# Cross-attention and mixture of experts: two-part fp32 scores in row halves, experts on sorted tokens, loops written out

### What is the reference?

```python
# layer 0 attention: K and V are the same product
Q = _split(q @ Wq.T, 16); K = _split(k @ Wq.T, 16); V = _split(v @ Wq.T, 16)   # k = v = context
scores = jnp.einsum('bhqd,bhkd->bhqk', Q, K) / jnp.sqrt(d_k)
out = jnp.einsum('bhqk,bhkd->bhqd', jax.nn.softmax(scores, axis=-1), V)
...
# layer 0 feed-forward: each token uses its two best experts of eight
top_vals, idx = jax.lax.top_k(softmax(xt @ gate_w.T), 2)
xs = xt[:, None, :] * weights[:, :, None]
for e in range(8):
    mask = (idx == e)
    h = silu(xs @ w1[e].T + b1[e]); x2 = h @ w2[e].T + b2[e]; x3 = xs @ w3[e].T + b3[e]
    y = y + sum(x2 * x3 * mask[:, :, None], axis=1)
z = (silu(xt @ sw1.T) * (xt @ sw2.T)) @ sw3.T
...
# layer 1: attention with separate Wq, Wk, Wv and biases; feed-forward: all 8 experts with gate weights
out = sum_e weights[..., e] * ((silu(x @ Wg[e]) * (x @ Wu[e])) @ Wd[e])
```

### Which lines change?

Keys and queries are kept in two fp32r parts, and three products of parts are stacked (48 rows). Two heads lie in one tile, one in partitions 0 to 63, one in 64 to 127. The runs of both go to neighbouring banks, two slots of two banks in all, and VectorE reduces 1,024 columns of two heads at once; the last 66 columns of four query blocks go into one slot. Keys, then values, then queries are projected. In layer 0 the values are made from the keys' parts, with a 0/1 matrix that places them. For the routed experts each token is scaled and written by an indirect DMA to its two places in a list sorted by expert, padded to 128 rows per expert; 40 tiles of 128 rows are computed, each with the weights whose number is loaded into a register; results are fetched back by indirect DMA in the next stage and added. All hardware loops are written out.

```diff
-PARTS = 3
-PAIRS = [(0, 0), (0, 1), (1, 0), (1, 1), (0, 2), (2, 0)]
-STACK = HD * len(PAIRS)
+PARTS = 2
+STACK = HD * len(PASSES)
 SHIFT = 2
-
-CUT = -(-NKEY // len(KCH))
-RUNS = [(k0, min(CUT, NKEY - k0)) for k0 in range(0, NKEY, CUT)]
-NRUN = len(RUNS)
-MAXES = TT * G * NRUN
+DUO = 2
+DUOS = G // DUO
+HALF = P // DUO
+DEPTH = HALF + STACK + SHIFT
+
+NRUN = NKEY // BANK
+REST = NKEY - NRUN * BANK + (NKEY - NRUN * BANK) % 2
+QUERY_BLOCKS = TT * DUOS
+BATCH = 4
+NRS = 2
+SLOTS_OF = BATCH * NRUN + 1
+MAXES = QUERY_BLOCKS // BATCH * SLOTS_OF
 SLOTS = KT * G
 RING = 3
+
+SLOTS_PER_TOKEN = 2
+ROUTED_TILES = NT * SLOTS_PER_TOKEN + E
+FAR = 1e6
...
-            LOADS = (2 * len(PAIRS) + 1) * 16
+            LOADS = (2 * len(PASSES) * DUO + 1) * 16
 
             def __init__(self, st, l, r):
-                self.keys = sb(st, f"a{l}_kst{r}", [STACK + SHIFT, G, NKEY], BF16)
-                self.queries = sb(st, f"a{l}_qst{r}", [STACK + SHIFT, G, S], BF16)
+                self.keys = sb(st, f"a{l}_kst{r}", [DEPTH, DUOS, NKEY], F32R)
+                self.queries = sb(st, f"a{l}_qst{r}", [DEPTH, DUOS, S], F32R)
                 self.values = sb(st, f"a{l}_va{r}", [P, KT, G, VW])
                 self.loaded, self.l = sem(f"a{l}_loaded{r}"), l
 
             def load(self, sp, u):
-                for s, (kpart, qpart) in enumerate(PAIRS):
-                    at = slice(s * HD, (s + 1) * HD)
-                    for dst, src in ((self.keys, kparts[self.l][kpart]), (self.queries, qparts[self.l][qpart])):
-                        sp.dma_start(dst[at], one(src, u).rearrange("o (j d) n -> d (o j) n", d=HD)).then_inc(self.loaded, 16)
+                for s, (kpart, qpart) in enumerate(PASSES):
+                    for x in range(DUO):
+                        at = slice(x * HALF + s * HD, x * HALF + (s + 1) * HD)
+                        for dst, src in ((self.keys, kparts[self.l][kpart]), (self.queries, qparts[self.l][qpart])):
+                            duos = one(src, u).rearrange("o (j x d) n -> x d (o j) n", x=DUO, d=HD)
+                            sp.dma_start(plain(dst[at]), duos[x]).then_inc(self.loaded, 16)
                 sp.dma_start(self.values[:].rearrange("p t j d -> p (t j d)"),
                              one(vals[self.l], u).rearrange("o p n -> p (o n)")).then_inc(self.loaded, 16)
+
+            def ones(self, eng, done):
+
+                for at in (HALF - 32, P - 32):
+                    eng.memset(plain(self.keys[at:min(at + 32, DEPTH)]), 1.0).then_inc(done, 1)
 
         class Projections:
...
+                        def keys_as_values(dst, k0, kn):
+
+                            terms = [(half, part) for half in range(C) for part in range(PARTS)]
+                            for n, (half, part) in enumerate(terms):
+                                last = nc.tensor.matmul(dst, parts[half][:, part, k0:k0 + kn], place[:, half, :],
+                                                        start=(n == 0), stop=(n == len(terms) - 1))
+                            return last
+
...
+                            for n in range(NKC):
+                                _, k0, kn = CHUNKS[n]
+                                pe.wait_ge(t_done, turn_of(b, -(-(k0 + kn) // (2 * P)) - 1) + 2)
+                                part(b, n, w_key, cxT)
...
+                                    if l == 0:
+                                        pe.wait_ge(k_done, b * NCH + len(KCH) + k0 // BANK + 1 + 1)
+                                        keys_as_values(vps[t % VB][0:kn, 0:D], k0, kn).then_inc(v_ready, 1)
+                                    else:
+                                        product(vps[t % VB][0:kn, 0:D], lambda h, c: cxT[h][:, c, k0:k0 + kn],
+                                                lambda h, c: w_val[h][:, c, :]).then_inc(v_ready, 1)
                                 if more:
...
-                LEAD = 18
-                EARLY = 8
-                NORM_AT = 27
+                LEAD = 8
+                EARLY = 4
+                NORM_AT = 6
                 TURN_AT = 10
...
+                        def duo(bank, at, r, q, k0, kn):
+
+                            t, j = divmod(q, DUOS)
+                            for x in range(DUO):
+                                rows_ = slice(x * HALF, x * HALF + STACK)
+                                last = nc.tensor.matmul(bank[:, x, at:at + kn], qst[r][rows_, j, t * P:(t + 1) * P],
+                                                        kst[r][rows_, j, k0:k0 + kn], start=True, stop=True)
+                            return last
+
                         def max_run(v, r, n):
 
-                            t, j, a = n // (G * NRUN), n // NRUN % G, n % NRUN
+                            batch, i = divmod(n, SLOTS_OF)
                             pe.wait_ge(run_free, v * MAXES + n + 1)
-                            k0, kn = RUNS[a]
-                            nc.tensor.matmul(run[a][:, 0:kn], qst[r][0:STACK, j, t * P:(t + 1) * P],
-                                             kst[r][0:STACK, j, k0:k0 + kn], start=True, stop=True).then_inc(run_ready, 1)
+                            if i < BATCH * NRUN:
+                                q, a = divmod(i, NRUN)
+                                last = duo(run[n % NRS], 0, r, batch * BATCH + q, a * BANK, BANK)
+                            else:
+                                for q in range(BATCH):
+                                    last = duo(run[n % NRS], q * REST, r, batch * BATCH + q, NKEY - REST, REST)
+                            last.then_inc(run_ready, 1)
 
                         def turn_max(v, bank):
 
                             pe.wait_ge(cols_ready, v + 2)
...
+                                    n, bank = t * G + j, score[(r + t * G + j) % NS]
+                                    at = slice(j % DUO * HALF, j % DUO * HALF + STACK + SHIFT)
                                     pe.wait_ge(exp_done, u * SLOTS + n + 1)
-                                    if t == TURN_AT and j == G - 1 and runs:
+                                    if t == TURN_AT and j == 0 and runs:
+                                        turn_max(u + 1, (r + n) % NS)
                                         pe.wait_ge(rows_ready, u + 2)
-                                    nc.tensor.matmul(score[(r + n) % NS][0:kn, :], kst[r][:, j, k0:k0 + kn], qst[r][:, j, :],
+                                    nc.tensor.matmul(bank[0:kn, :], kst[r][at, j // DUO, k0:k0 + kn], qst[r][at, j // DUO, :],
                                                      start=True, stop=True).then_inc(s_ready, 1)
-                                    if t == TURN_AT and j == 2 and runs:
...
-                        with pe.Fori(1, LOOPS - 1) as i:
+                        for i in range(1, LOOPS - 1):
...
                         def maximum(v, r, n):
-                            a = n % NRUN
+                            batch, i = divmod(n, SLOTS_OF)
                             dve.wait_ge(run_ready, v * MAXES + n + 1)
-                            nc.vector.reduce_max(part_max[r][:, n // NRUN, a:a + 1], run[a][:, 0:RUNS[a][1]], AX_X
-                                                 ).then_inc(run_free, 1)
+                            if i < BATCH * NRUN:
+                                at, a = (batch * BATCH + i // NRUN) * DUO, i % NRUN
+                                ins = nc.vector.reduce_max(part_max[r][:, at:at + DUO, a], run[n % NRS][:], AX_X)
+                            else:
+                                at = batch * BATCH * DUO
+                                dst = part_max[r][:, at:at + BATCH * DUO, NRUN].rearrange("p (q x) -> p q x", x=DUO)
+                                ins = nc.vector.reduce_max(dst, run[n % NRS][:, :, 0:BATCH * REST].rearrange(
+                                    "p x (q n) -> p q x n", q=BATCH), AX_X)
...
+            def tensor(self, pe, bank):
+
+                pe.wait_ge(self.picks_ready, 1)
+                counts = bank[:, 0:(NT + 1) * E]
+                flat = self.picked[:].rearrange("p t e -> p (t e)")
+                nc.tensor.matmul(counts, self.before[:], flat, start=True, stop=False)
+                for n in range(1, NT + 1):
+                    last = nc.tensor.matmul(counts[:, n * E:], self.every[:], flat[:, 0:(NT + 1 - n) * E], start=False, stop=(n == NT))
+                last.then_inc(self.counts_ready, 1)
+                pe.wait_ge(self.counts_read, 1)
+
...
+            def scale_rows(self, dve, xn, rows_, n):
+
+                k = n % len(rows_)
+                t, slot = divmod(n, SLOTS_PER_TOKEN)
+                if n >= len(rows_):
+                    dve.wait_ge(self.scattered[k], 16 * (n // len(rows_)))
+                nc.vector.tensor_scalar(rows_[k][:], xn[:, t, :], self.scale[:, slot, t:t + 1], None, ALU.mult).then_inc(self.scaled, 1)
+
+            def scatter(self, pool, rows_, n):
+
+                k = n % len(rows_)
+                t, slot = divmod(n, SLOTS_PER_TOKEN)
```

(101 more changed lines are left out.)

870 lines of the change are left out of this document (483 added, 387 removed).

### What does the profiler show before the change?

The page is one execution under the profiler, slowest core; times in us unless marked ns, Lnnn a source line. Parts: engine busy times, 40 slices in busy tenths (PEclk is TensorE's granted clock), DMA queues, the critical chain, the costliest instruction groups (busy, mean ns, idle before and its releaser), DMA issues. The chain is left out here.

```text
span 2377.8 us, 41667 instructions
## 1 busy us (share of the span) xinstructions
PE 2207.3 (93%) x12994; PEld 1244.6 (52%) x12994; DVE 1748.9 (74%) x3521; ACT 1283.8 (54%) x2343; POOL 424.6 (18%) x406
## 2 busy tenths in 40 slices
PE   6888999999999779999988889999999999689999
PEld 5742333333333368899987733333333332478888
DVE  6787888787887254788887789887888884555444
ACT  4416777676777532323325407776777778333332
POOL 2340000000000012566662230000000000023322
PEclk9978999999999889999998969999999999899999
DMA  5592443434350300112104682344444530200001
GB/s 173 208 223 36 65 61 54 57 56 58 55 72 7 103 24 22 63 36 71 58 1 159 198 172 38 50 64 55 61 55 60 66 49 16 54 27 15 25 14 36
DMA packets 106576, 161.56 MB, mean 68 GB/s; under 512 B 30912, under 2 KB 75568, under 8 KB 105368
## 3 DMA queue, kind: packets, MB, share of 16 engines
q1 hardware_dynamic: 102816, 146.32, 31.6%
q0 software_dynamic: 3584, 13.12, 1.6%
HBM read 112.32 MB, written 46.80 MB: 67 GB/s over the span
## 5 line engine op out<-in xcount | busy, mean ns | idle before, releaser
L809 DVE TENSOR_REDUCE a_part_max<-a_run 128x1 f32<-128x401 f32 (+1 forms) x2048 | 1026.5, 567 | 169.4 <-PE a_run L666 166.7
L783 ACT ACTIVATE a_prob<-a_score 128x512 f32<-128x512 f32 (+1 forms) x1664 | 893.6, 598 | 294.5 <-PE a_score L708 286.2
L666 PE MATMUL a_run<-a_kst,a_qst 96*128 96x401 bf16 (+1 forms) x2048 | 646.8, 351 | 10.4 <-DVE a_att L823 5.0
L708 PE MATMUL a_score<-a_qst,a_kst 98*128 98x512 bf16 (+1 forms) x1664 | 625.1, 385 | 25.5 <-ACT a_prob L783 10.2
L666 PEld LDWEIGHTS a_run<-a_kst,a_qst 96*128 96x128 bf16 x2048 | 198.9, 99 | 519.0 <-DVE a_part_max L809 348.4
L690 PE MATMUL a_o_ps<-a_prob,a_va 128*17 128x512 f32 (+1 forms) x3328 | 444.8, 604 | 5.5 <-ACT a_o_sb L770 4.2
L708 PEld LDWEIGHTS a_score<-a_qst,a_kst 98*128 98x128 bf16 (+1 forms) x1664 | 163.8, 100 | 207.6 <-ACT a_prob L783 70.5
L607 POOL TENSOR_TENSOR a_max_cols<-a_neg_max,a_zero 128x16 bf16<-128x16 f32 x32 | 7.1, 222 | 1155.2 <-DVE a_neg_max L814 1155.2
L1310 ACT ACTIVATE e_hidden<-e_hpre,e_b1c 128x512 f32<-128x512 f32 x64 | 44.0, 719 | 192.3 <-DVE e_hpre L1364 190.1
L1565 DVE TENSOR_TENSOR golden_hidden<-golden_sg,golden_ups 128x512 f32<-128x512 f32 x64 | 43.9, 688 | 127.6 <-PE golden_ups L136 84.1
L690 PEld LDWEIGHTS a_o_ps<-a_prob,a_va 128*17 128x17 f32 (+1 forms) x3328 | 57.5, 95 | 143.3 <-ACT a_prob L783 113.8
(11 more groups left out here) (208 smaller groups left out, 2447.9 us busy)
## 6 DMA issues: line engine op xcount, KB each, us to landing
a_kst<-kparts SPq DMA_DIRECT2D x192, 200.1 KB, 7.8
kparts<-p_parts SPq DMA_DIRECT2D x48, 400.2 KB, 3.7
vals<-p_vst SPq DMA_DIRECT2D x8, 1768.0 KB, 8.9
a_va<-vals SPq DMA_DIRECT2D x32, 442.0 KB, 11.0
cx<-in_ctx POOLq DMA_DIRECT2D x8, 1536.0 KB, 11.1
a_qst<-qparts SPq DMA_DIRECT2D x192, 64.0 KB, 8.1
e_srow<-score_rows SPq DMA_DIRECT2D x8, 1024.0 KB, 7.7
qparts<-p_parts SPq DMA_DIRECT2D x48, 128.0 KB, 2.5
```

Source lines behind the costliest of these rows:

```text
L666: nc.tensor.matmul(run[a][:, 0:kn], qst[r][0:STACK, j, t * P:(t + 1) * P], kst[r][0:STACK, j, k0:k0 + kn], start=True, stop=True).then_inc ...
L708: nc.tensor.matmul(score[(r + n) % NS][0:kn, :], kst[r][:, j, k0:k0 + kn], qst[r][:, j, :], start=True, stop=True).then_inc(s_ready, 1)
L783: nc.scalar.activation(prob[(t % 2 if t < KT - 1 else 2) * G + j][0:kn, :], score[(r + t * G + j) % NS][0:kn, :], ACT.Exp, scale=SCALE).th ...
L809: nc.vector.reduce_max(part_max[r][:, n // NRUN, a:a + 1], run[a][:, 0:RUNS[a][1]], AX_X).then_inc(run_free, 1)
```

### How fast was the old version?

| | us |
|---|---|
| median of 3 runs (lowest to highest) | 2377.81 (2371.59 to 2380.66) |
| span of the profiled execution | 2377.8 |
| TensorE busy | 2207.3 (93%) |
| VectorE busy | 1748.9 (74%) |
| ScalarE busy | 1283.8 (54%) |
| GpSimd busy | 424.6 (18%) |
| stretch 0 to 152: projections, layer 0 | 152 |
| 152 to 196: first maxima | 44 |
| 196 to 806: attention | 610 |
| 806 to 850: output projection and norm | 44 |
| 850 to 945: router and shared expert | 95 |
| 945 to 1243: routed experts | 298 |
| 1243 to 1390: projections, layer 1 | 147 |
| 1390 to 2060: first maxima, attention | 670 |
| 2060 to 2377: router and experts, layer 1 | 317 |

### What happened to the run time?

Run time went down by 7.2%.

The changed kernel takes 2209.07 us in the median of four runs (2196.65 to 2240.82) against 2374.7 us; the ratio is 0.928 (95% interval 0.924 to 0.933). Ratios are taken without single runs of a lower granted clock (here the one of 2240.82 us, 0.921 for 0.943; one of seven later runs of the kernel before took 2532.37 us at 0.823). The profiled execution has a span of 2197.7 us, 180.1 us less than the one of before.

What follows compares the result with a forecast made beforehand. The prediction took TensorE to pace attention before the change, and closely matched engines coupled by PSUM banks after it. 2378 - 140 (attention, first maxima) - 35 (loops) - 92 (experts) - 20 (projections) = 2091, given as 2100 us, range 1990 to 2240.

Steps and rivals of the forecast that it cites:

- the sorted experts: Routed experts of layer 0: 40 tiles of sorted rows replace 128 tile-expert pairs in the 298 us stage; net 92 us less.
- 3.7 us a sorted tile: Routed experts, layer 0: each of forty tiles of 128 sorted rows takes 3.7 us, 148 us for all.
- 28 us for the weights: Routed experts, layer 0: all expert weights cost 28 us on top of the tiles.
- 30 us more in the stage before: Stage before the routed experts: sorting and 32 scatters lengthen it by 30 us.
- the length of an attention unit: Attention, both layers: a unit of one batch and four heads takes 33.3 us; over 32 units 125 us less.
- All three capacities: Attention, per unit: TensorE needs about 30 us with overlapping row halves, VectorE about 29.5 us, ScalarE 28 us.
- their coupling by PSUM banks: Attention: engines are coupled by two and three PSUM banks, so the unit is put at 33.3 us, above each engine's need.
- First maxima: Start of attention in each layer: the first maxima save a further 15 us in all.
- Written-out loops: Loops, whole kernel: writing them out removes some six pauses of 7 us like that at 400 to 450 us; 35 us.
- Projections: Projections, both layers: third part and some layer 0 value matmuls go, but stores are 8 bytes for 6; 20 us less.
- The strongest way to a slower kernel: Attention and experts: halves don't overlap, unit 41 us (120 us more), sorted tile 7 us; ends near 2460 us; slower 0.05.
- attention with its loops: Attention, both layers: 125 us less from shorter units and 35 us from written-out loops, without the first maxima.

### Why the time came out as it did

**The main cause of the gain is the sorted experts.** Their stage fell from 295.9 to 145.1 us, and with only the dense experts put back, the kernel took 2332.35 us instead of 2209.07. Of the 165.6 us between the medians before and after, 123 hang on it. The prediction named 92 us net for it. Its mechanism was right, most of its sizes were too careful: 3.7 us a sorted tile, where the transposes and products of one follow the next at 2.8 us (five tiles from 959.15 to 973.37 us), which makes 114 us for 40 and not 148; 28 us for the weights, where the first tile's products begin after 25 us (926.92 to 951.64 us); and 30 us more in the stage before, where 14.2 us were measured. That it would cost 13.4 us in the projections of layer 1 was missing: they take 131.1 us with dense experts and 144.5 us where GpSimd fetches and adds the sorted rows.

**The step that failed is the length of an attention unit.** (A unit is one batch and four heads; there are 32.) The prediction summed the busy time of each engine, about 30 us or less, added 3 us for their coupling by PSUM banks, and came to 33.3 us, 125 us less in all. At the full clock a unit fell only from 37.7 to 36.1 us. All three capacities were judged about rightly: the row halves work at once, VectorE reads 1,024 columns in 1.13 us (the distance of two reductions while the first maxima are made, 141.99 to 143.12 us), ScalarE makes an exponential in 0.52 us. But none of them sets the pace. It is a ring of waits through the three banks for scores: ScalarE's last exponential of a key tile (128 rows of the context) frees a bank, TensorE makes one score and then weighs the values, which holds it for 0.98 us, and only then makes the score that ScalarE waits for. One turn takes 2.59 us, with the products for the maxima beside it and without them, and 13 key tiles are 33.7 us; 2.4 us come on top, half of them where the maxima are turned.

Two runs show it. With half of VectorE's reductions left out, a unit took 35.8 us and the kernel 2203.48 us, the same as with all of them. In a kernel with half of the maxima left out, products and reductions, a fourth score bank and nothing else brought the unit from 35.3 to 31.3 us and the kernel from 2282.97 to 2093.46 us. Summed busy time told nothing of the ring. The last unit of layer 0 before the change, which has no run products, would have: 2.39 us a key tile, 31 us in all, and with the same 2.4 us 33.5 us as an estimate, so that the forecast's 33.3 us was about the least that even bf16 scores allow. The fp32 form then lengthened a turn by 0.20 us, 2.6 us a unit. The prediction had no such term.

Both attention stages together lost 51 us. By the length of the units that is 43 us from the faster units, 23 us from pauses at the loops' jumps and the low clock behind them, 12 us lost again in the last units (32.4 us for 30.2 in layer 0; 40.2 us for 30.2 in layer 1, where the clock fell), and 2 us lost before the first full unit of each layer.

Of the 0.20 us, half is the score itself, which reaches ScalarE 0.53 us after the weighing instead of 0.42. The other half stands between the start of the last score and the weighing, 0.43 us instead of 0.32, where the engine changes from row halves to column groups. The Trainium skill, page "TensorEngine Tiling (Array Packing)", Key Properties, says that changing the tiling mode drains TensorE. The 0.43 us agree with it but do not separate the drain from the score's own time; before the change the engine changed from the whole array to column groups at the same place.

**First maxima: wrong in direction.** The prediction gave 15 us for both layers; they took 13.4 us more (43.3 to 49.4 and 38.8 to 46.1). VectorE sets this stage and reads the same columns, so all products and their reductions went from 32.4 us (146.63 to 178.98) to 30.8 us (137.75 to 168.53) only. After them TensorE waits for the row of maxima to come by DMA: 11.60 us in layer 0 where it was 7.22 us, 10.35 us in layer 1 where it was 2.73 us. From the issue of this row to the first score 16.9 us pass in layer 0 (170.18 to 187.11 us), where it was 9.7 us (180.21 to 189.87). Loads of keys and queries for later units are under way there and take some 15 us each to land. With dense experts put back TensorE still waited 10.76 us in layer 0, so it is not the sorting; what holds the row back was not tested further.

**Written-out loops: the place right, the price mostly the clock.** The prediction took the loss of 7 us at 400 to 450 us for a pause at the jump, and counted six such, 35 us. In attention there are four jumps, and the units at them were 22.7 us longer than the 37.7 us of the others (40.9, 41.8, 41.8 and 39.3 us in layer 0). Finer windows of the kernel before show the pause and what followed it:

```profile
420.00:425.00 5.00, 2.75 (x17) 0.83 (x9) 3.00 (x7) 2.16 (x5) 0.00 (x0) 0.91 0.67 101
425.00:430.00 5.00, 4.37 (x15) 1.21 (x16) 2.30 (x6) 3.02 (x6) 0.00 (x0) 0.50 1.12 118
430.00:435.00 5.00, 5.00 (x19) 1.33 (x18) 2.49 (x5) 2.25 (x5) 0.00 (x0) 0.57 1.11 118
```

TensorE stood for 2.3 of 5 us, and then ran at half the clock for some 9 us. With the loops of attention put back into the changed kernel it took 2231.75 us for 2209.07. In layer 0 the units at the jumps took 36.1 us like all others. In layer 1 TensorE stood 1.35 and 1.31 us at the jumps, the clock fell behind both (0.50 for 10 us behind the first), at one place without a jump and for longer in the last unit, and the stage took 23 us longer. So in this kernel the jump itself cost 0 to 1.4 us; the rest is time at half the clock. Why layer 0 had no pause stays open, and the loops of the other stages were not put back.

**Projections:** 20 us were expected in all and 3.5 us came (-8.9 and +5.4). Without the fetching back the one of layer 1 takes 131.1 us and the expectation is nearly met (17 us).

The strongest way to a slower kernel did not occur in either half: the row halves overlap, and a sorted tile takes 2.8 us, not 7. The forecast of 2100 us was 109 us too low, the range up to 2240 us held the 2209.07 us, in part by luck: attention with its loops fell 109 us short of the forecast (160 expected, 51 measured), the first maxima 28 us and the projections 16.5 us, and the expert stages with the one before them gave 45 us more than expected.

### What carries over to other kernels?

When several engines are each 80 to 97% busy, look for the ring that ties them before forecasting a gain from lighter work: follow one buffer from its release round to its next release in a stretch where the other work is absent, as in the last unit. A pace that is the same with and without the work next to it points to a ring, and one buffer more can be worth more than a faster engine: here 4.0 us a unit against 0.3 us for half of the reductions. The fourth bank was measured only with half of the maxima left out; with all of them TensorE and VectorE are busy 48 and 42 us of 50, the banks of attention would have to be shared out anew (now three for scores, four for run products, one for the weighed values), and what it would give there is not known. Work left out (computing each token for its own experts) paid more than expected; work made faster inside a ring paid a third of what was expected.

### What did the runs show of the hardware?

Less work for TensorE went with a slower kernel. With half of the run products and reductions of attention left out, the kernel took 2282.97 us instead of 2209.07, with a mean granted clock of 0.882 instead of 0.943: TensorE was busy 45.6 us of 50 at the full clock (48 in the changed kernel), and stretches at 0.50, 1.2 GHz for 2.4, came between, 35 us long in one place:

```profile
450.00:455.00 5.00, 4.56 (x28) 1.63 (x28) 2.58 (x4) 4.02 (x9) 0.00 (x0) 0.96 0.23 50
455.00:460.00 5.00, 5.00 (x21) 2.35 (x13) 1.65 (x4) 2.51 (x5) 0.00 (x0) 0.50 1.11 130
...
485.00:490.00 5.00, 5.00 (x22) 1.27 (x14) 1.38 (x2) 2.30 (x5) 0.25 (x2) 0.50 0.00 0
```

With the products back and half of the reductions still missing it took 2203.48 us. There was no long pause before such a fall: in the 39 us before the one at 454.49 us TensorE's longest idle time was 0.67 us. Four falls (229.59, 342.03, 454.49 and 683.91 us) began at the same place of a unit, the weighing of its first key tile, which then took 1.9 us for 1.05; other units passed that place at the full clock. The kernels without these products had two runs each (mean clocks of 0.882 and 0.880, and with a fourth score bank 0.919 and 0.907), and all four lie below the four runs with the products and half of the reductions (0.927 to 0.940). So few runs do not say how firm this is. The last unit of layer 1 after the change shows the same thing: with only scores and weighings left, TensorE was busy 4.1 to 4.6 of each 5 us at the full clock and fell to half of it at 1830 us, after which a key tile took 4.05 us (weighings at 1830.74 and 1834.79) instead of 2.59:

```profile
1825.00:1830.00 5.00, 4.27 (x24) 1.22 (x24) 0.00 (x0) 3.96 (x8) 0.00 (x0) 1.00 0.06 14
1830.00:1835.00 5.00, 4.56 (x17) 1.27 (x21) 0.00 (x0) 3.19 (x8) 0.00 (x0) 0.54 0.00 0
1835.00:1840.00 5.00, 4.74 (x20) 0.94 (x12) 0.00 (x0) 2.56 (x5) 0.00 (x0) 0.50 0.00 0
```

The last unit of layer 0 had the same work and kept its clock, and so did both last units before the change (30.2 us each), so what a lighter load brings is at most a chance of falling, not a certainty. The Trainium skill, page "TensorE: Matmul & The Clock Gate", Part 1, says that the throttled clock is the default and TensorE's activity releases it. The comparison of the two kernels with half of the maxima, with and without the products, agrees with that.
